# Small operations of norms, routing and one expert's share move from VectorE to GpSimd and ScalarE, with new tables of the side work

## The chip, the cores and the metric

The kernel runs on one core of one Trainium2 chip. The metric is the device time of one execution in microseconds (us), from a median of several runs. Two executions of this kernel differ by about 0.1%.

## The reference, cut to what matters

Sixteen sequences of 256 tokens of 128 channels go through one block: a norm with modulation, a Mamba layer in both directions, a gated residual, a second norm with modulation, eight experts of which each token takes two, and a second gated residual.

```python
h = layernorm(x) * (1 + ca) + sa
x = x + ga * 0.5 * (mamba_f(h) + flip(mamba_b(flip(h))))
h = layernorm(x) * (1 + cb) + sb
x = x + gb * ffn(h)
# mamba: state 16 for each of 256 channels, step by step over the 256 tokens
h = h * exp(d_t * A) + (d_t * u_t) * B_t;   y_t = sum_n h * C_t
# ffn
top2, idx = top_k(h @ router_w.T, 2);  w = softmax(top2)
out = sum_j w[j] * (gelu(h @ w1[idx[j]]) @ w2[idx[j]])
```

sa, ca, ga, sb, cb and gb come per sequence from a small product; |ga| and |gb| are held at 0.25 or more.

## The kernel before

**Tiling.** A chunk is two sequences (CB = 2), 512 tokens; there are NCH = 8 chunks. Iteration i of the main loop scans chunk i forwards (steps 0 to 15, one for each of the 16 states) and backwards (steps 16 to 31), and carries beside it the rest of chunk i - 1 (residual, second norm, routing, experts) and the preparation of chunk i + 1. Iteration 0 has nothing behind it. Iteration 7 has nothing to prepare, works its backward half by sequences, and the experts of its own chunk follow in a tail. Iterations 2 to 6 are one loop in the program.

**A step.** ScalarE writes `decay` = exp(delta * A) into PSUM, in a ring of two (L805). GpSimd writes `drive` = du * B into SBUF, in a ring of four (L1417). VectorE runs the scan, `state`, from both (L1094), and after every even scan one product `hc` = state * C for the two states before (L1105). TensorE adds the hc up in PSUM (`nsum`), two at each even step. SyncE's queue loads the rows of B and C, in rings of four.

**Side work.** All else stands in tables that are written out, from which each engine reads what it does behind which step: PE_SIDE, ACT_SIDE, DVE_SIDE, POOL_SIDE and SP_SIDE, and tables with LAST for iteration 7. An engine works strictly in this order, and each piece waits for what it needs. The pieces that matter here: `ln1` and `res` with the second norm's statistics (VectorE, L1077, L1127, L1084), their last three operations `norm_terms` (L1068), `root` for 1/sqrt (GpSimd, L1375), `xn1`, `xn2`, `mod1`, `mod2` (ScalarE: normalise and modulate), `router` and `hid0a` to `hid7b` (TensorE), `routeA` and `routeB` (VectorE, L1133, L1153), `gapexp`, `raw` and `gelu` (ScalarE), `eo0` to `eo7` (TensorE), `comb0` to `comb7` (VectorE, L1168: acc is set or added to, four instructions each), `finish` (GpSimd, L1438: gate and second residual). TensorE's side work goes through two PSUM banks, "0" and "1", the figure behind the slash in PE_SIDE; a use waits until the one before it in its bank was read.

**Functions of ScalarE.** Exp, silu, ln and gelu come from different tables, so a group of another function between two decays costs a table load ahead of it and one behind it.

**BESIDE** gives a step of GpSimd a rule: with the number b, the drive of step s waits until the hc of all steps before s - b is done (L1417), so that it starts right behind an hc. Steps without an entry wait for their buffers only.

**Semaphores.** ROOT and ROUTE count the increments of root and of routing per iteration. `routed` holds GpSimd back until VectorE has written the weights wexp.

Of the kernel before, what the change touches and what calls it, by code (L numbers as in the profile page):

```python
# [1534 lines left out]
```

## Time and profile before

| what | value |
|---|---|
| median of 3 runs | 1221.33 us (1220.71 to 1222.34) |
| the profiled execution itself | 1223.07 us |
| its span, first to last instruction | 1221.3 us |
| busy: VectorE, TensorE, ScalarE, GpSimd | 1048.1, 949.6, 889.4, 752.5 us |
| hc by all iterations | 316.8 us in 120, and 20.3 in 8 of the last half iteration |
| scans | 581.5 us in 256 |
| idle of VectorE before scans | 84.9 us |

Times of instructions are from one profiled execution. Busy time counts instructions; waiting is not in it, but an instruction that has begun and is held up by another engine counts as busy for all of its time. L12 is line 12 of the kernel. An arrow names who ended an idle time.

### The profile page before, as it was taken

What the parts mean: (1) busy time and instruction counts of PE and PEld (TensorE: products, weight loads), DVE (VectorE), ACT (ScalarE), POOL (GpSimd) and SP (SyncE); (2) the same over time, 40 slices, a digit from 0 to 9 for tenths busy, and PEclk for the clock granted to TensorE, in tenths of its full rate; (3) what the DMA queues carried; (4) which work ended last, traced back from release to release, by engine and by line L of the source; (5) the groups of instructions that cost most, each with busy time, mean ns of one, the idle gap of its engine ahead of it and who ended that gap; (6) DMA issues with size and microseconds to landing.
All of it is one profiled execution on the core that took longest, in us unless ns stands there. A gap on an engine that the chain in (4) does not pass through costs nothing. (4 is left out here: it accounts for less than half of the span.)

```text
span 1221.3 us, 16818 instructions
## 1 busy us (share of the span) xinstructions
PE 949.6 (78%) x5128; PEld 705.3 (58%) x5128; DVE 1048.1 (86%) x1057; ACT 889.4 (73%) x1321; POOL 752.5 (62%) x360
## 2 busy tenths in 40 slices
PE   6666658788767887778787887779877797875778
PEld 4455455557546564556656575466645575564567
DVE  1799899899889889898898998898898988898954
ACT  5775647969678786879779686788868696785533
POOL 0576675756776577567667567765775676584610
PEclk9778869799989999799897999898987998988879
DMA  4343343335343445333443354443443343443300
GB/s 166 120 130 117 124 144 124 112 95 174 122 115 134 119 118 142 105 127 128 124 131 113 97 168 122 115 130 121 124 134 109 125 137 105 136 127 112 102 9 10
DMA packets 82521, 145.59 MB, mean 119 GB/s; under 512 B 8880, under 2 KB 17328, under 8 KB 82352
## 3 DMA queue, kind: packets, MB, share of 16 engines
q1 hardware_dynamic: 82480, 145.08, 39.4%
q8 instruction: 21, 0.34, 0.1%
q14 instruction: 20, 0.16, 0.0%
...
## 5 line engine op out<-in xcount | busy, mean ns | idle before, releaser
L1434 POOL TENSOR_TENSOR drive<-du,b_sb 128x1024 f32<-128x1024 f32 x240 | 616.9, 2597 | 319.7 <-DVE hc L1117 282.2
L1102 DVE TENSOR_TENSOR_SCAN state<-decay,drive 128x1024 f32<-128x1024 f32 x256 | 581.5, 2279 | 84.9 <-ACT decay L827 57.7
L827 ACT ACTIVATE decay<-delta,amat 128x510 f32<-128x510 f32 x480 | 309.3, 680 | 91.7 <-DVE state L1102 90.4
L455 PE MATMUL yT<-wt,hc 128*128 128x128 f32 x1920 | 265.6, 299 | 72.9 <-DVE hc L1117 72.8
L1117 DVE TENSOR_TENSOR hc<-state,c_sb 128x2048 f32<-128x2048 f32 x120 | 316.8, 2640 | 0.7 <-DMA c_sb<-bc_rows 0.5
L455 PEld LDWEIGHTS yT<-wt,hc 128*128 128x128 f32 x1920 | 244.7, 156 | 104.6 <-DVE hc L1117 77.7
L553 PE MATMUL bank<-h2T,wt 128*128 128x512 f32 x224 | 128.4, 688 | 49.6 <-ACT hT L750 24.6
L404 PE MATMUL bank<-hT,wconv 128*128 128x512 f32 x256 | 129.1, 656 | 13.3 <-ACT u L756 10.9
L559 PE MATMUL bank<-wt,g 128*128 128x128 f32 x896 | 116.7, 289 | 24.2 <-ACT g L887 19.9
L559 PEld LDWEIGHTS bank<-wt,g 128*128 128x128 f32 x896 | 111.3, 203 | 38.1 <-ACT g L887 27.8
L827 ACT ACT_TABLE_LOAD x77 | 98.8, 1283 | 1.4
L404 PEld LDWEIGHTS bank<-hT,wconv 128*128 128x128 f32 x256 | 52.6, 214 | 75.0 <-issue 59.0
L553 PEld LDWEIGHTS bank<-h2T,wt 128*128 128x128 f32 x224 | 38.6, 209 | 83.6 <-ACT hT L750 26.3
L877 ACT COPY g<-bank 128x512 f32<-128x512 f32 x56 | 32.4, 580 | 51.5 <-PE bank L553 51.5
L1415 POOL TENSOR_TENSOR du<-delta,u 128x1024 f32<-128x1024 f32 x15 | 35.3, 2355 | 53.9 <-ACT delta L791 48.9
L1181 DVE SCALAR_TENSOR_TENSOR acc<-bank,wexp,acc 128x128 f32<-128x128 f32 x196 | 54.6, 340 | 8.1 <-PE bank L559 7.5
L1429 POOL TENSOR_TENSOR drive<-du,b_sb 128x1024 f32<-128x1024 f32 x16 | 41.3, 2601 | 26.8 <-DVE hc L1112 24.3
L756 ACT ACTIVATE u<-bank,wt 128x512 f32<-128x512 f32 x32 | 21.7, 687 | 30.3 <-PE bank L404 30.1
L426 PE MATMUL bank<-dtwb,xdbl 9*128 9x256 f32 x128 | 34.0, 394 | 11.8 <-ACT sp_r L787 9.4
L412 PE MATMUL bank<-wt,hT 128*128 128x256 f32 x128 | 38.0, 431 | 2.9 <-ACT u L756 2.9
L823 ACT ACTIVATE decay<-delta,amat 128x255 f32<-128x255 f32 x64 | 26.5, 464 | 13.5 <-DVE state L1102 13.5
L437 PE MATMUL bank<-wt,sp_r 128*128 128x128 f32 x128 | 24.2, 322 | 15.6 <-ACT sp L799 8.0
...
## 6 DMA issues: line engine op xcount, KB each, us to landing
b_sb<-bc_rows SPq DMA_DIRECT2D x256, 256.0 KB, 4.1
c_sb<-bc_rows SPq DMA_DIRECT2D x256, 256.0 KB, 3.8
...
```

Source lines behind the costliest of these rows:

```text
L404: last = nc.tensor.matmul(dst, wconv[:, d, j, k * P:(k + 1) * P], hT[:, :, at:at + SEQ], start=(j == 0), stop=(j == TAPS - 1))
L412: last = nc.tensor.matmul(dst[:, h * DI:(h + 1) * DI], hT[:, b, at:at + P], inw[:, d, DI:2 * DI], start=True, stop=True)
L455: last = nc.tensor.matmul(yT[:, s, k * P:(k + 1) * P], hc[:, n % HB, k, s * P:(s + 1) * P], ident, start=False, stop=(n == NS - 1 and k == ...
L553: nc.tensor.matmul(dst, w1[:, e, k * P:(k + 1) * P], h2T[:], start=True, stop=True).then_inc(h_full, 1)
L559: mm = nc.tensor.matmul(dst[:, s * DM:(s + 1) * DM], g[:, e % GB, k, s * P:(s + 1) * P], w2[:, e, k, :], start=(k == 0), stop=(k == KF - 1))
L827: nc.scalar.activation(seqs(decay, r)[:, k, :, here], delta[:, d, k, :].rearrange("p (b t) -> p b t", b=CB)[:, :, here], ACT.Exp, scale=am ...
L1102: nc.vector.tensor_tensor_scan(state[:, n % SB, :][:, rng], decay[:, n % DRING, :][:, rng], drive[:, r, :][:, rng], 0.0, ALU.mult, ALU.add ...
L1117: nc.vector.tensor_tensor(hc[:, n % HB:n % HB + 2], state[:, n % SB:n % SB + 2, :].rearrange("p j (k c) -> p j k c", k=ND), c_sb[:, n % CR ...
L1181: nc.vector.scalar_tensor_tensor(out=acc[:, s, :], in0=part, scalar=wexp[:, s, e:e + 1], in1=acc[:, s, :], op0=ALU.mult, op1=ALU.add).then ...
L1415: nc.gpsimd.tensor_tensor(du[:, d], delta[:, d], u[:, d], ALU.mult).then_inc(du_done, 1)
L1429: nc.gpsimd.tensor_tensor(pairs(drive, r), du[:, d, :, b * SEQ:(b + 1) * SEQ].unsqueeze(1) .to_broadcast([P, 2, ND, SEQ]), b_sb[:, r, :].r ...
L1434: nc.gpsimd.tensor_tensor(seqs(drive, r), du[:, d].rearrange("p k (b t) -> p k b t", b=CB), b_sb[:, r, :].rearrange("p (b t) -> p b t", b= ...
```

## The change

1. `norm_terms` goes. `root` on GpSimd computes var, varh and mneg itself, ahead of the pow; ROOT is 9. It stands behind step 8 instead of 9.
2. `routeA` and `routeB` become `route` (VectorE, step 10), which ends with the indices, and `recip` (step 14). GpSimd gets `gap` (step 12) and `weigh` (step 15, behind `duB`), ScalarE the 1 + e.
3. `comb0` goes from VectorE (step 15) to ScalarE (step 16).
4. The gate rows of a chunk are copied by ScalarE (`gbnow`, step 1) to a fixed tile, from which `finish` reads.
5. An entry of BESIDE can have a "+": then the drive waits, where the step it looks back to has side work of VectorE, for the last piece of this as well.
6. All tables are new. The tail is as it was, but for its own semaphore count of root and one copy of gate rows ahead of it.

```diff
 def root(m, halves):                     # GpSimd
+    nc.gpsimd.tensor_tensor(var[:, which], mv[:, which, :, 1], eps_t[:, which], ALU.add).then_inc(root_s, 1)
+    nc.gpsimd.tensor_scalar(varh[:, which], mv[:, which, :, 1], EPS, -0.5, ALU.add, ALU.mult).then_inc(root_s, 1)
+    nc.gpsimd.tensor_scalar(mneg[:, which], mv[:, which, :, 0], -1.0, None, ALU.mult).then_inc(root_s, 1)
+    pool.wait_ge(root_s, n0 + 3)
     nc.gpsimd.tensor_tensor(rstd[:, which], var[:, which], minus_half[:, which], ALU.pow).then_inc(root_s, 1)
...
+def gaps(c):                             # GpSimd, behind step 12
+    pool.wait_ge(route_s, ROUTE * (c + 1))
+    if not first_chunk(c):
+        pool.wait_ge(gap_exp, 2 * c)
+    nc.gpsimd.tensor_tensor(gap[:], top[:, :, 1:2], top[:, :, 0:1], ALU.subtract).then_inc(gap_done, 1)
+    nc.gpsimd.tensor_copy(top_f[:], top_i[:, :, 0:2]).then_inc(pick_s, 1)
+    pool.wait_ge(pick_s, PICK * c + 1)
+    nc.gpsimd.tensor_tensor(pick[:], iota8..., top_f[:]..., ALU.subtract).then_inc(pick_s, 1)
+    pool.wait_ge(pick_s, PICK * c + 2)
+    nc.gpsimd.tensor_tensor(held_p[:], one[:], one[:], ALU.mult)
+    nc.gpsimd.tensor_scalar(pick[:], pick[:], 0.0, None, ALU.is_equal).then_inc(pick_s, 1)
+def weights(c):                          # GpSimd, behind step 15
+    pool.wait_ge(gap_exp, 2 * c + 1)
+    if not first_chunk(c):
+        pool.wait_ge(comb_s, NE * TT * c)
+    pool.wait_ge(pick_s, PICK * c + 3)
+    nc.gpsimd.tensor_tensor(pick[:, 1], pick[:, 1], gap_e[:].to_broadcast([P, TT, NE]), ALU.mult).then_inc(pick_s, 1)
+    pool.wait_ge(pick_s, PICK * c + 4)
+    nc.gpsimd.tensor_tensor(pick[:, 0], pick[:, 0], pick[:, 1], ALU.add).then_inc(pick_s, 1)
+    pool.wait_ge(pick_s, PICK * c + 5)
+    pool.wait_ge(recip_s, c + 1)
+    nc.gpsimd.tensor_tensor(wexp[:], pick[:, 0], gate[:, :, 1:2].to_broadcast([P, TT, NE]), ALU.mult).then_inc(wexp_done, 1)
 def gate_exp(c):                         # ScalarE
...
+    nc.scalar.activation(gate[:, :, 0:1], gap_e[:], ACT.Identity, bias=one[:, 0:1]).then_inc(gap_exp, 1)
+def first_share(src, c):                 # ScalarE, comb0
+    act.wait_ge(o_full, NE * c + 1)
+    act.wait_ge(wexp_done, c + 1)
+    if not first_chunk(c):
+        act.wait_ge(stored, 16 * c)
+    for s in range(TT):
+        nc.scalar.activation(acc[:, s, :], src[:, s * DM:(s + 1) * DM], ACT.Identity,
+                             scale=wexp[:, s, 0:1]).then_inc(comb_s, 1)
+def gb_of(i):                            # ScalarE, gbnow
+    c = i - 2
+    act.wait_ge(drive_done, NSTEP * i + 1)
+    nc.scalar.copy(gb_now[:], gb_rows[:, bass.ds(CB * c, CB), :]).then_inc(gb_set, 1)
+def recip(c):                            # VectorE
+    dve.wait_ge(gap_exp, 2 * (c + 1))
+    if not first_chunk(c):
+        dve.wait_ge(wexp_done, c)
+    nc.vector.reciprocal(gate[:, :, 1:2], gate[:, :, 0:1]).then_inc(recip_s, 1)
...
 def drive_step(i, t, q, d, n, head):     # GpSimd
-    beside = int(BESIDE.get(NS * d + n, "0"))
-    if beside and head > RING:
-        pool.wait_ge(hc_done, t - beside - 1)
+    rule = BESIDE.get(NS * d + n, "0")
+    if rule != "0" and head > RING:
+        pool.wait_ge(*clear_of(t, NS * d + n, i, int(rule[0]), rule[1:] == "+"))
+def clear_of(t, s, i, beside, with_side):
+    at = s - beside - 1
...
+    if with_side and pieces:
...                                      # the semaphore and count of the last piece of step at
+    return hc_done, t - beside - 1
```

The tables of iterations 0 to 6:

```diff
-PE_SIDE = {0: "convB0/1 ybB0/0 convB1/1 ybB1/0", 2: "out/0 xdB/1 attT/0 dtB0/1", 3: "dtB1/1", 4: "zB0/0", 7: "zB1/1 gr0/1 ln2T/0", 8: "ln1T/1", 9: "hid0a/1 router/1 hid0b/0 deB0/1 deB1/0 gr1/1 hid1a/1", 10: "hid1b/1 eo0/0", 12: "gr2/1 eo1/1 hid2a/0", 16: "hid2b/1 gr3/1 ybF0/0 ...", 18: "xdF/0", 20: "hid3a/0 hid3b/1", 22: "dtF0/1 dtF1/0", 23: "eo2/1 eo3/0 hid4a/1 ...", 24: "eo4/1", 26: "eo5/0 deF0/1 deF1/0 hid6a/1 ... eo6/1 eo7/0"}
+PE_SIDE = {0: "convB0/1 ybB0/0 convB1/1 ybB1/0", 1: "out/0 xdB/1 attT/0 dtB0/1 dtB1/0", 2: "zB0/0", 5: "zB1/1 ln2T/1", 7: "ln1T/0", 9: "gr0/0 hid0a/1 router/0 hid0b/0 deB0/1 deB1/0 gr1/0", 10: "hid1a/1", 11: "hid1b/0", 12: "eo0/0 eo1/1 gr2/0 hid2a/0", 16: "gr3/1 hid2b/1 ybF0/0 ...", 17: "xdF/1 hid3a/0", 18: "hid3b/1", 21: "dtF0/1 dtF1/0", 22: "eo2/1 eo3/0 hid4a/1 ...", 25: "eo4/1", 26: "eo5/0 deF0/1 deF1/0 hid6a/1 ... eo6/1 eo7/0"}
-ACT_SIDE = {3: "uB0 yB0", 4: "uB1 yB1", 6: "att xdB dtB0", 7: "dtB1", 8: "xn2 spBexp", 9: "zB0 zB1 xn1", 10: "mod2", 11: "gr0 mod1", 12: "raw0a spBadd spBln uDB raw0b", 13: "gapexp deB0", 14: "deB1 gr1 gelu0 gelu1a", 16: "gelu1b", 18: "raw2a raw2b", 19: "gr2 yF0 yF1", 20: "gr3", 21: "uF0 uF1 zF0 zF1", 23: "xdF gelu2 gelu3a gelu3b", 24: "dtF0", 25: "dtF1 spFexp spFadd", 27: "raw4a raw4b gelu4 gelu5a gelu5b", 28: "uDF spFln", 30: "deF0 deF1 raw6a raw6b gelu6 gelu7a gelu7b"}
+ACT_SIDE = {1: "gbnow", 3: "uB0", 4: "yB0 uB1 yB1", 6: "att xdB dtB0 dtB1", 7: "spBexp", 8: "xn2", 9: "zB0 zB1", 10: "xn1", 11: "mod2 mod1 uDB gr0", 12: "raw0a spBadd raw0b spBln", 13: "deB0 gapexp", 14: "deB1 gr1 gelu0 gelu1a gelu1b", 16: "gr2 comb0", 18: "raw2a gr3 raw2b", 19: "yF0 gelu2 yF1", 21: "uF0 uF1 zF0 zF1", 23: "xdF gelu3a gelu3b", 24: "dtF0 dtF1", 25: "spFexp", 26: "spFadd", 27: "uDF raw4a raw4b gelu4 gelu5a gelu5b", 29: "spFln", 30: "deF0", 31: "deF1 raw6a raw6b gelu6 gelu7a gelu7b"}
-DVE_SIDE = {5: "ln1 res", 11: "routeA", 13: "routeB", 15: "comb0", 16: "comb1", 24: "comb2", 25: "comb3", 27: "comb4", 28: "comb5", 31: "comb6 comb7"}
+DVE_SIDE = {3: "ln1", 5: "res", 10: "route", 14: "recip", 16: "comb1", 25: "comb2 comb3", 27: "comb4", 28: "comb5", 31: "comb6 comb7"}
-POOL_SIDE = {4: "finish", 9: "root", 15: "routed duB", 30: "duF"}
+POOL_SIDE = {5: "finish", 8: "root", 12: "gap", 15: "duB weigh", 31: "duF"}
-BESIDE = {0: "3", 1: "3", 3: "3", 4: "3", 5: "2", 6: "3", 7: "3", 10: "2", 11: "3", 12: "3", 15: "3", 16: "3", 17: "2", 18: "3", 19: "2", 20: "1", 21: "3", 22: "1", 23: "3", 24: "1", 25: "3", 26: "2", 27: "3", 31: "2"}
+BESIDE = {0: "2+", 1: "2", 2: "3+", 3: "2", 4: "3", 5: "3+", 6: "1", 7: "2", 8: "3", 9: "2", 11: "3+", 12: "2", 13: "2", 14: "3+", 16: "1+", 18: "2+", 19: "2", 20: "1+", 22: "1+", 23: "2", 24: "3", 26: "1", 28: "1", 31: "3"}
-SP_SIDE = {2: "x_in", 6: "x1", 9: "store", 11: "rowsB", 24: "rowsF"}
+SP_SIDE = {5: "x_in", 7: "x1 store", 10: "rowsB", 24: "rowsF"}
```

gr0 to gr3 run in iteration 0 only.

## Rows read from the trace of the kernel before

**Rows 1.** The page, part 1: busy us (share of the span) xinstructions.

```profile
PE 949.6 (78%) x5128; PEld 705.3 (58%) x5128; DVE 1048.1 (86%) x1057; ACT 889.4 (73%) x1321; POOL 752.5 (62%) x360
```

**Rows 2.** Busy time by stretch: length, then us (x instructions) of PE, PEld, DVE, ACT, POOL.

```profile
41.00:173.80 132.80, 84.37 (x444) 65.27 (x444) 123.32 (x61) 84.12 (x126) 93.18 (x41) 0.78 0.44 132
...
885.30:1027.50 142.20, 114.42 (x630) 84.27 (x628) 127.60 (x130) 110.98 (x161) 94.96 (x43) 0.90 0.42 124
1027.50:1166.00 138.50, 100.74 (x517) 74.01 (x518) 127.59 (x120) 94.17 (x162) 85.26 (x45) 0.86 0.39 113
```

**Rows 3.** Grouped instructions of VectorE, 458.6 to 600.8: busy us, mean ns | idle before.

```profile
L1102 DVE TENSOR_TENSOR_SCAN state<-decay,drive 128x1024 f32<-128x1024 f32 x32 | 72.7, 2279 | 11.2 <-ACT decay L827 7.5 <-ACT decay L816 3.4 <-POOL drive L1434 0.3
L1117 DVE TENSOR_TENSOR hc<-state,c_sb 128x2048 f32<-128x2048 f32 x16 | 41.1, 2566 | 0.0
...
L1179 DVE TENSOR_SCALAR acc<-bank,wexp 128x128 f32<-128x128 f32 x4 | 1.1, 331 | 0.0
```

**Rows 4.** Timeline of VectorE, one middle iteration: start us, us, what [idle before it].

```profile
480.29 2.28 DVE L1102 TENSOR_TENSOR_SCAN state<-decay,drive 128x1024 f32<-128x1024 f32 x1
...
486.63 0.86 DVE L1073 TENSOR_SCALAR var<-mv 128x8 f32<-128x8 f32 x1
...
487.55 2.27 DVE L1102 TENSOR_TENSOR_SCAN state<-decay,drive 128x1024 f32<-128x1024 f32 x1
489.75 2.26 DVE L1117 TENSOR_TENSOR hc<-state,c_sb 128x2048 f32<-128x2048 f32 x1
...
504.47 2.29 DVE L1102 TENSOR_TENSOR_SCAN state<-decay,drive 128x1024 f32<-128x1024 f32 x1 [3.69 <-ACT decay L827]
...
513.43 0.15 DVE L1145 TENSOR_TENSOR gap<-top 128x4 f32<-128x4 f32 x1
...
514.01 2.29 DVE L1102 TENSOR_TENSOR_SCAN state<-decay,drive 128x1024 f32<-128x1024 f32 x1
...
520.60 0.41 DVE L1156 TENSOR_SCALAR gate<-gap_e 128x4 f32<-128x4 f32 x1
...
521.04 0.18 DVE L1161 RECIPROCAL gate<-gate 128x4 f32<-128x4 f32 x1
...
521.62 2.29 DVE L1102 TENSOR_TENSOR_SCAN state<-decay,drive 128x1024 f32<-128x1024 f32 x1
...
563.05 2.29 DVE L1102 TENSOR_TENSOR_SCAN state<-decay,drive 128x1024 f32<-128x1024 f32 x1 [1.41 <-ACT decay L827]
...
596.46 2.29 DVE L1102 TENSOR_TENSOR_SCAN state<-decay,drive 128x1024 f32<-128x1024 f32 x1 [3.36 <-ACT decay L816]
```

**Rows 5.** Timeline of GpSimd, same iteration.

```profile
489.89 2.19 POOL L1387 TENSOR_TENSOR newton<-newton,varh 128x8 f32<-128x8 f32 x1
...
492.72 0.20 POOL L1393 TENSOR_TENSOR shift<-mneg,rstd 128x8 f32<-128x8 f32 x1
498.72 13.64 POOL L1434 TENSOR_TENSOR drive<-du,b_sb 128x1024 f32<-128x1024 f32 x5 [5.79 <-DVE hc L1117]
```

**Rows 6.** Timeline of ScalarE, same iteration.

```profile
493.04 1.65 ACT L858 ACTIVATE xn<-x,shift,rstd 128x128 f32<-128x128 f32 x4 [1.88 <-POOL shift L1393]
...
500.02 1.65 ACT L742 ACTIVATE xn<-x_in,shift,rstd 128x128 f32<-128x128 f32 x4 [0.80 <-PE bank L393]
501.69 1.28 ACT L827 ACT_TABLE_LOAD   x1
...
504.22 1.00 ACT L865 ACTIVATE h2T<-bank,mods 128x256 f32<-128x256 f32 x2
...
524.38 1.30 ACT L827 ACTIVATE decay<-delta,amat 128x510 f32<-128x510 f32 x2
```

**Rows 7.** Timeline of TensorE, same iteration.

```profile
507.40 2.07 PE L553 MATMUL bank<-h2T,wt 128*128 128x512 f32 x2 [4.27 <-ACT hT L750]
510.23 1.88 PE L548 MATMUL bank<-wt,h2T 128*128 128x8 f32 x8 [0.76 <-ACT g L877]
```

**Rows 8.** Timeline of VectorE, iteration 0.

```profile
64.02 2.33 DVE L1075 TENSOR_SCALAR mneg<-mv 128x4 f32<-128x4 f32 x1
```

More of the change, by code:

```diff
@@ L65 @@
+ACT_LAST = {1: "gbnow", 3: "uB0", 4: "yB0 uB1 yB1", 6: "att xdB dtB0 dtB1", 7: "spBexp", 8: "xn2", 9: "zB0 zB1", 10: "spBadd", 11: "mod2 uDB", 12: "raw0a raw0b spBln", 13: "deB0 deB1 gapexp", 14: "gelu0 gelu1a gelu1b", 16: "comb0", 17: "raw2a raw2b", 18: "yF0", 20: "gelu2 yF1 gelu3a", 21: "gelu3b", 24: "raw4a", 26: "raw4b gelu4 gelu5a gelu5b", 27: "ty0", 29: "tatt0 raw6a", 30: "raw6b", 31: "txn0 gelu6 gelu7a gelu7b tmod0"}
 DVE_PRE_LAST = {1: "gateB", 17: "gateF", 25: "tgate0"}
-DVE_LAST = {5: "res", 11: "routeA", 13: "routeB", 15: "comb0", 16: "comb1", 22: "comb2 comb3", 27: "comb4 comb5", 28: "tres0", 31: "comb6 comb7 tra0"}
@@ L67 @@
-POOL_LAST = {4: "finish", 9: "root", 15: "routed duB", 31: "troot0"}
+DVE_LAST = {5: "res", 10: "route", 14: "recip", 16: "comb1", 21: "comb2", 22: "comb3", 26: "comb4", 28: "comb5", 29: "tres0", 31: "comb6 tra0 comb7"}
+POOL_LAST = {5: "finish", 8: "root", 12: "gap", 15: "duB", 16: "weigh", 31: "troot0"}
 FFN = [f"hid{e}{h}" for e in range(NE) for h in "ab"] + [f"eo{e}" for e in range(NE)]
-AFTER = ("routed ybB0 ybB1 out attT ln2T router yB0 yB1 att xn2 mod2 gapexp gateB res routeA routeB x1".split() + FFN
+AFTER = ("gbnow gap weigh ybB0 ybB1 out attT ln2T router yB0 yB1 att xn2 mod2 gapexp gateB res route recip x1".split() + FFN
@@ L969, in side @@
                     gate_exp(c)
+                elif piece == "gbnow":
+                    if not (isinstance(i, int) and i < 2):
+                        gb_of(i)
+                elif piece == "comb0":
+                    first_share(bank[dict(LAST_ORDER if first_chunk(i - LC) else PE_ORDER)["eo0"]], c)
                 elif piece.startswith("gr"):
@@ L1033, in _ @@
             iteration(1, ONCE)
+            act.wait_ge(gb_s, BATCH // 4)
             with act.Fori(2, NCH - 1) as i:
@@ L1184, in _ @@
+                for s in range(TT):
+                    nc.vector.scalar_tensor_tensor(out=acc[:, s, :], in0=src[:, s * DM:(s + 1) * DM],
+                                                   scalar=wexp[:, s, e:e + 1], in1=acc[:, s, :], op0=ALU.mult,
+                                                   op1=ALU.add).then_inc(comb_s, 1)
             bank_of, last_bank_of = dict(PE_ORDER), dict(LAST_ORDER)
@@ L1293, in side @@
                     norm2(i + 1, also=not first_chunk(i - NCH + 1))
-                elif piece == "routeA":
-                    route_a(bank[(last_bank_of if first_chunk(i - LC) else bank_of)["router"]], c)
-                elif piece == "routeB":
-                    route_b(c)
+                elif piece == "route":
+                    route(bank[(last_bank_of if first_chunk(i - LC) else bank_of)["router"]], c)
+                elif piece == "recip":
+                    recip(c)
                 else:
```

144 lines of the change are left out of this document (67 added, 77 removed).

## The prediction

> **What bounds the kernel now.** The busy line of the page comes first: VectorE is busy 86% of the span, ScalarE 73%, GpSimd 62% [rows 1]. That is an average, so the next view is the table of stretches, cut at the scan of step 0 of each iteration [rows 2]. Of the middle iterations one row stands for six (173.8 to 1027.5), which repeat to 0.4 us: 142.2 us each, of which VectorE is busy some 128. Before them stands iteration 0 (132.8 us), behind them iteration 7 (138.5 us) and a tail (1221.3 - 1166.0 = 55.3 us). Nine tenths of VectorE's time in a middle iteration is work; the gain has to come from there or from its 13 us of idle.
>
> The grouped instructions of one middle iteration say of what the work consists [rows 3]: 32 scans, 72.7 us, which never vary; 16 products hc, 41.1 us; the expert shares, the norms, the routing. An hc that nothing disturbs takes 2.26 [rows 4], so 16 of them are 36.2 us, and 41.1 - 36.2 = 4.9 us are lost in them. The rows of GpSimd show where: five drives in a row take 13.64 [rows 5], while two scans and an hc take 2.2 + 2.2 + 2.2 us, so an hc meets a running drive and waits for its end, and the next drive waits for the hc. In the same way a GpSimd product of 8 elements, 0.20 us by itself, took 2.19 when an hc began beside it at 489.75 [rows 4, 5]. Scans and expert shares (one operand in PSUM) show no such lengthening.
>
> The same group gives VectorE's idle: 11.2 us before scans, nearly all of it for a decay of ScalarE [rows 3]. Single cases are 3.69 before the scan of step 10, 1.41 before that of step 24, and 3.36 before that of step 31 [rows 4]. So two things alternate as the bound: VectorE's own work, and ScalarE's bursts (a GELU group between two table loads) that make a decay late; between them nothing else counts for more than 1.2 us.
>
> **The change part by part, for one middle iteration.** Durations are those of the profiled execution.
>
> (a) Norm terms. var, varh and mneg leave VectorE. From the start of var to the next scan is 487.55 - 486.63 = 0.92 us [rows 4], where var itself waited 0.7 us behind a drive; without that they cost 0.3. I take 0.6. On GpSimd they are three operations of about 0.28 us pitch, 0.8 us in front of the pow. xn2 waits for that chain (it ended at 492.92 [rows 5], xn2 began at 493.04 [rows 6]). root stands one step earlier, behind drive 8, and drives 6, 7, 8 now go together behind hc 4 (7 us), so I get xn2 at 13.1 us after hc 4's end instead of 12.8: no gain, no loss.
>
> (b) gap, top_f and the comparison: 514.01 - 513.43 = 0.58 us saved [rows 4]. On GpSimd they are four 8-to-64-element operations and a one-element one. No row shows a small GpSimd operation of 64 elements; it lies between 0.20 (8 elements) and 2.73 (1024, 13.64/5) [rows 5]; by elements 0.2 + 56/1016 x 2.5 = 0.34. All five: 1.5 us (1 to 2.5, or up to 2.2 more if an hc falls in). They hold up drive 13 until the route is done.
>
> (c) Route B: 521.62 - 520.60 = 1.02 us, of which the reciprocal, 0.18, stays [rows 4]: 0.84 saved. The exponent's partner (1 + e) goes to ScalarE, well under the 0.5 us that one 128x256 of mod2 takes (504.22, [rows 6]); three operations go to GpSimd behind duB.
>
> (d) Expert 0's share: four instructions, 1.1 us busy, 1.02 elapsed [rows 3], go to ScalarE at step 16. There they cost as much as the four of xn, 1.65 us [rows 6]; by the 0.5 us of a 128x256 they would be 2.0 at most. The copy of the gate rows adds at most 0.5. ScalarE gets 2.3 us more, 113 of 142.
>
> VectorE's work so falls by 0.6 + 0.58 + 0.84 + 1.02 = 3.0 us (2.7 to 3.4).
>
> (e) The tables. The number of table loads per iteration stays at 22 (I counted the groups of foreign functions between decays: eleven in either table). What moves: xn1 goes behind the decay of step 10; before, it stood ahead of it with its 1.65 us and a 0.8 us wait [rows 6], so about 2.5 of the 3.69 us stall go. What is late next is the router: route now stands at step 10 on VectorE, one step earlier, and follows mod2 (ScalarE), hid0a (2.07) and router (1.88) on TensorE [rows 7]. I walk this through from hc 4's end, 480.29 [rows 4]: xn2 to 14.7, decay 9 (1.30 [rows 6]) to 15.9, the silu z group to 19.5 (a load and two silus, 2.4 us, end where xn1's wait of 0.8 begins, and a load of 1.28 follows [rows 6]), decay 10 to 20.8, xn1 to 22.4, decay 11 to 23.7, mod2 to 24.7. TensorE has sums of hc until 25 to 26, then hid0a and router: done at 28.6 to 30. VectorE has scan 10 from 20.8 and hc 10 behind it and is free at 25.2. A wait of 3.4 to 4.8 us takes the place of the stall; at step 12 before and after are level (33.5 against 33.7). From there ScalarE's chain (mod1, uD, raw0a, softplus ln, raw0b, two deB, three GELUs) brings the decay of step 15 at 45.4, against 524.38 + 1.30 - 480.29 = 45.4 before [rows 6]. So the 2 us of (a) to (c), all saved ahead of step 15, find no use as such; (d) lies behind it and counts.
>
> Behind step 15: gelu2 leaves the group at 23 (1.0 us less ahead of decay 24, of whose stall of 1.41 that much goes) for the group at 19, where VectorE has the gate and does not wait; the conv, silu group at 21 stays as it is. The GELU group of experts 6 and 7 moves from 30 to 31: the 3.36 stall before scan 31 becomes one of about 2 before comb7 and scan 0. With (d): 1.0 + 1.0 + 1.4 = 3.4.
>
> (f) The drives' rules. 4.9 us of lengthened hc are in play. I lay the drives by the new table against the scans: hc 16, which met three drives in a row, is freed (1.4), hc 12 (gap work, then drives 13 and 14, 6.2 us for a room of 4.4) and hc 28 (drives 28, 29, 30, 7 us for 5.4) meet one. 4 to 6 us again: I take nothing, with -3 to +3 kept for the range. The "+" rules act at two steps only, 14 (route) and 16 (recip).
>
> Here a rule of the skill speaks against the change. What the rows show is the 2.19 and the 13.64 above [rows 5]. The Trainium skill, Perfetto Trace Analysis, section Optimizing Scalar/DVE Operations, says that moving operations between VectorE and GpSimd might not help since they share a read port. By that sentence alone (a) and (b) would bring nothing, and only what goes to ScalarE would count.
>
> **The sum.** A middle iteration: work saved 3.0 (if it all counted), by the walk 3.4 less 0.4 for what I can't see: 3.0. Six of them 18. Iteration 7 has the routing too, but its waits are other ones: 2. Iteration 0 saves its norm terms, in which mneg alone took 2.33 behind a drive [rows 8], some 3.5 in all, and gets three drives where 4.4 us of scans stand (2.6) and root before drive 9: 0. Start and tail: no edit on their path but three small operations ahead of root(0), which end before the modulation is there; 0. Total 20. Own time of the profiled execution 1223.07 (span 1221.3): 1203.1. It lies 1.7 over the median 1221.33, so I forecast 1202 as a median. A change under 0.2%, 2.4 us, could not be told from none.
>
> **The rivals.**
>
> R1, ScalarE takes over. The saved work lies ahead of ScalarE-bound decays throughout and ScalarE has 2.3 us more. For it: 11.2 us of idle before scans, all ScalarE's [rows 3], and my own walk to step 15. Against it: ScalarE idled 31 us of 142 [rows 2]. Gain about 1 us an iteration, 6 in all, 1216. Chance 0.17.
>
> R2, the route wait comes on top: slower. The place is route at step 10. If scan 10 still starts late (xn2 is held by a longer root, its operations each blocked by hc 6 as the 2.19 was) and VectorE then stands 4 to 5 us for the router while behind it drive 13 waits for the gap work and meets hc 12 and 14 (2 us), an iteration loses 6 and saves 3.0 + 1.0. It decides once these waits exceed the 3 to 4 us that are saved. Against it: before, the router's result was there within 0.2 us of need (510.23 + 1.88 = 512.1 [rows 7]). Loss 2 x 6: 1234. Chance 0.16.
>
> R3, all counts: the work saved and the stalls removed add up, since the hc are less disturbed with the new rules (-3). 3.0 + 2.4 per iteration, 5.4 x 6 = 32: 1190. Chance 0.22.
>
> **How the numbers follow.** Forecast 0.45 (gains of 2 to 4 us an iteration, 1196 to 1210), R3 0.22, R1 0.17, R2 0.16. Range 1187 to 1224: it holds the forecast and R1 and most of R3, and leaves out half to two thirds of R2. Faster by over 0.2%: forecast and R3, and most of R1 (0.13): 0.80. Within 0.2%: 0.05. Slower: 0.15.
>
> **What would show it.** Middle period near 139 us. VectorE's busy time of it about 125. (a) to (d): no var, varh, mneg, gap, pick rows on VectorE; four acc of ScalarE near 0.4 us each; if these took 0.8, (d) is wrong. (e): the idle before scan 10 down to 1 or 2 us and a new wait of VectorE's logits for TensorE's router, 3 to 5 us; if that row is missing, the gain is larger; scan 24 with under 0.5, scan 31 with none. (f): 16 hc in 40 to 42 us; under 38 speaks for R3. GpSimd's gap work 1.5 us: above 3, R2. The forecast is wrong if the period stays at 141 or more, or if the time comes from iteration 0 or the tail.

## The result and the profile after

The changed kernel took 1175.61 us (median of 4 runs, 1173.59 to 1178.03), the kernel before 1221.02 beside it (4 runs, 1219.88 to 1222.34): ratio 0.9627, 95% interval 0.9615 to 0.9639, so 45 us faster. The forecast was 1202, the range 1187 to 1224: direction right, size less than half, result outside the range. A second set of runs of the same kernel gave 1178.71 (1172.62 to 1182.53; ratio 0.9627, interval 0.9593 to 0.966). It scatters more than the kernel before, so in what follows a difference under 4 us between two variants is not read as one.

The page of the profiled execution (1173.59 us, span 1171.8), parts 1 and 5; it answers [rows 1]:

```profile
PE 926.3 (79%) x5128; PEld 694.6 (59%) x5128; DVE 1027.9 (88%) x953; ACT 894.5 (76%) x1363; POOL 752.4 (64%) x444
...
L1119 DVE TENSOR_TENSOR_SCAN state<-decay,drive 128x1024 f32<-128x1024 f32 x256 | 579.6, 2277 | 38.4 <-ACT decay L833 25.7
...
L1134 DVE TENSOR_TENSOR hc<-state,c_sb 128x2048 f32<-128x2048 f32 x120 | 323.8, 2699 | 9.7 <-PE yT L461 9.7
...
L1174 DVE SCALAR_TENSOR_TENSOR acc<-bank,wexp,acc 128x128 f32<-128x128 f32 x196 | 54.9, 342 | 16.2 <-PE bank L565 15.9
```

VectorE's busy time fell from 1048.1 to 1027.9, by 20.2 us. The forecast gain was 20. The span fell by 49.5, so the other 29.3 us are idle time of VectorE that went: before scans it has 38.4 where it had 84.9. Half of these 46.5 us came back as waits for TensorE: 9.7 us before hc (0.7 before the change), 16.2 before the expert shares (8.1), 7.3 before the logits (none). The hc did not get shorter: 120 of them take 323.8 against 316.8.

The stretches, cut at the start of the scan of step 0 (iteration 0, one middle iteration, iteration 7, and the end from the last scan on):

```profile
41.00:166.60 125.60, 83.26 (x440) 67.83 (x441) 115.07 (x57) 83.07 (x125) 90.01 (x44) 0.80 0.45 137
442.60:579.10 136.50, 113.81 (x631) 83.45 (x630) 126.03 (x115) 111.70 (x167) 93.26 (x54) 0.91 0.44 130
988.70:1122.80 134.10, 102.25 (x538) 76.65 (x535) 122.86 (x106) 95.36 (x166) 86.79 (x56) 0.85 0.40 117
1122.80:1134.70 11.90, 9.26 (x74) 8.41 (x74) 7.74 (x23) 3.48 (x7) 4.08 (x2) 1.00 0.01 2
```

Where the 49.5 us went, by differences of such cuts. The column "before" is cut in the same way, and so differs from [rows 2], where iteration 0 ends at 173.8, 2.1 us behind the scan of step 0 (171.7), and the middle iterations are cut in near equal lengths. From scan to scan they take 144.4, 143.3, 141.5, 142.8, 142.1 and 141.6 us: they do not repeat to 0.4 us, as the prediction read.

| stretch | before | after | gain | forecast |
|---|---|---|---|---|
| iteration 0 | 130.7 | 125.6 | 5.1 | 0 |
| iterations 1 to 6 | 855.7 | 822.1 | 33.6 | 18 |
| iteration 7, to its last scan | 138.4 | 134.1 | 4.3 | 2 |
| last scan to the end | 55.6 | 49.0 | 6.6 | 0 |

The timelines of one middle iteration around the route answer [rows 4 to 7]; columns as there. VectorE:

```profile
479.28 3.63 DVE L1134 TENSOR_TENSOR hc<-state,c_sb 128x2048 f32<-128x2048 f32 x1
482.83 4.46 DVE L1119 TENSOR_TENSOR_SCAN state<-decay,drive 128x1024 f32<-128x1024 f32 x2
487.21 2.26 DVE L1134 TENSOR_TENSOR hc<-state,c_sb 128x2048 f32<-128x2048 f32 x1
489.98 0.19 DVE L1152 COPY logits<-bank 128x32 f32<-128x32 f32 x1 [0.51 <-PE bank L554]
...
491.30 4.45 DVE L1119 TENSOR_TENSOR_SCAN state<-decay,drive 128x1024 f32<-128x1024 f32 x2
495.67 4.39 DVE L1134 TENSOR_TENSOR hc<-state,c_sb 128x2048 f32<-128x2048 f32 x1
...
509.94 2.29 DVE L1119 TENSOR_TENSOR_SCAN state<-decay,drive 128x1024 f32<-128x1024 f32 x1 [0.72 <-POOL drive L1481]
```

GpSimd:

```profile
489.62 2.35 POOL L1481 TENSOR_TENSOR drive<-du,b_sb 128x1024 f32<-128x1024 f32 x1 [4.21 <-DVE hc L1134]
491.93 0.20 POOL L1397 TENSOR_TENSOR gap<-top 128x4 f32<-128x4 f32 x1
...
492.87 0.39 POOL L1405 TENSOR_SCALAR pick<-pick 128x64 f32<-128x64 f32 x1
493.24 9.04 POOL L1481 TENSOR_TENSOR drive<-du,b_sb 128x1024 f32<-128x1024 f32 x3
...
504.57 2.28 POOL L1412 TENSOR_TENSOR pick<-pick,gap_e 128x32 f32<-128x32 f32 x1
```

ScalarE:

```profile
476.27 1.65 ACT L864 ACTIVATE xn<-x,shift,rstd 128x128 f32<-128x128 f32 x4 [2.67 <-POOL shift L1391]
...
482.82 1.30 ACT L833 ACTIVATE decay<-delta,amat 128x510 f32<-128x510 f32 x2
484.06 1.63 ACT L748 ACTIVATE xn<-x_in,shift,rstd 128x128 f32<-128x128 f32 x4
...
486.82 0.99 ACT L871 ACTIVATE h2T<-bank,mods 128x256 f32<-128x256 f32 x2
...
505.45 1.30 ACT L833 ACTIVATE decay<-delta,amat 128x510 f32<-128x510 f32 x2
...
508.00 1.11 ACT L889 ACTIVATE acc<-bank,wexp 128x128 f32<-128x128 f32 x4
```

TensorE:

```profile
488.13 1.02 PE L559 MATMUL bank<-h2T,wt 128*128 128x512 f32 x2
488.99 0.95 PE L554 MATMUL bank<-wt,h2T 128*128 128x8 f32 x8
```

The walk of the forecast can be laid on these. hc 4 ended at 463.06. xn2 began 13.2 us later (forecast 13.1), decay 10 was done at 21.1 (20.8), mod2 at 24.7 (24.7), TensorE began hid0a at 25.1 (25 to 26). Up to here ScalarE and TensorE are within half a microsecond of the walk. Then router ended at 26.9 instead of 28.6 to 30, because hid0a and router took 1.02 and 0.95 us, not 2.07 and 1.88 as in [rows 7]. On VectorE scan 10 began at 22.0 in place of 20.8, not for its decay but because hc 8 took 3.63 us beside a drive that ran until 480.77 (row 479.28; row 482.83 is scans 9 and 10), so VectorE was free at 26.4, not 25.2. The wait at the logits was 0.51 us here, 7.3 us in all seven iterations that route, 1.8 at the longest; forecast: 3.4 to 4.8 each. The decay of step 15 was done at 43.7 (row 505.45), not at 45.4.

### The profile page after: what moved, and what is told of

Read it like the earlier page. It is cut to its first block and busy times, and to the rows that moved or that the text cites. A ratio compares the mean times of both kernels' runs of the same rounds, so it can differ in the third digit from the quotient of the medians.

```text
span 1171.8 us, 16894 instructions
## 1 busy us (share of the span) xinstructions
PE 926.3 (79%) x5128; PEld 694.6 (59%) x5128; DVE 1027.9 (88%) x953; ACT 894.5 (76%) x1363; POOL 752.4 (64%) x444
## 5 line engine op out<-in xcount | busy, mean ns | idle before, releaser
L1481 POOL TENSOR_TENSOR drive<-du,b_sb 128x1024 f32<-128x1024 f32 x240 | 587.2, 2470 | 314.3 <-DVE hc L1134 263.5
L1119 DVE TENSOR_TENSOR_SCAN state<-decay,drive 128x1024 f32<-128x1024 f32 x256 | 579.6, 2277 | 38.4 <-ACT decay L833 25.7
L1134 DVE TENSOR_TENSOR hc<-state,c_sb 128x2048 f32<-128x2048 f32 x120 | 323.8, 2699 | 9.7 <-PE yT L461 9.7
L461 PEld LDWEIGHTS yT<-wt,hc 128*128 128x128 f32 x1920 | 248.6, 157 | 82.0 <-DVE hc L1134 52.6
L559 PE MATMUL bank<-h2T,wt 128*128 128x512 f32 x224 | 125.4, 669 | 39.4 <-DVE acc L1174 22.6
L410 PE MATMUL bank<-hT,wconv 128*128 128x512 f32 x256 | 126.8, 646 | 10.9 <-ACT u L762 10.9
L565 PE MATMUL bank<-wt,g 128*128 128x128 f32 x896 | 109.7, 280 | 13.0 <-ACT g L911 12.4
L565 PEld LDWEIGHTS bank<-wt,g 128*128 128x128 f32 x896 | 105.1, 195 | 21.6 <-ACT g L911 20.5
L559 PEld LDWEIGHTS bank<-h2T,wt 128*128 128x128 f32 x224 | 38.6, 205 | 81.0 <-DVE acc L1174 29.2
L1174 DVE SCALAR_TENSOR_TENSOR acc<-bank,wexp,acc 128x128 f32<-128x128 f32 x196 | 54.9, 342 | 16.2 <-PE bank L565 15.9
L399 PE MATMUL bank<-wt,xn 128*128 128x128 f32 x60 | 14.9, 396 | 52.5 <-ACT szT L768 45.0
L1476 POOL TENSOR_TENSOR drive<-du,b_sb 128x1024 f32<-128x1024 f32 x16 | 39.4, 2483 | 26.5 <-DVE hc L1129 21.8
L399 PEld LDWEIGHTS bank<-wt,xn 128*128 128x128 f32 x60 | 10.3, 204 | 56.3 <-ACT szT L768 47.8
```

What stands on the lines that cost most here:

```text
L410: last = nc.tensor.matmul(dst, wconv[:, d, j, k * P:(k + 1) * P], hT[:, :, at:at + SEQ], start=(j == 0), stop=(j == TAPS - 1))
L461: last = nc.tensor.matmul(yT[:, s, k * P:(k + 1) * P], hc[:, n % HB, k, s * P:(s + 1) * P], ident, start=False, stop=(n == NS - 1 and k == ...
L559: nc.tensor.matmul(dst, w1[:, e, k * P:(k + 1) * P], h2T[:], start=True, stop=True).then_inc(h_full, 1)
L565: mm = nc.tensor.matmul(dst[:, s * DM:(s + 1) * DM], g[:, e % GB, k, s * P:(s + 1) * P], w2[:, e, k, :], start=(k == 0), stop=(k == KF - 1))
L1119: nc.vector.tensor_tensor_scan(state[:, n % SB, :][:, rng], decay[:, n % DRING, :][:, rng], drive[:, r, :][:, rng], 0.0, ALU.mult, ALU.add ...
L1134: nc.vector.tensor_tensor(hc[:, n % HB:n % HB + 2], state[:, n % SB:n % SB + 2, :].rearrange("p j (k c) -> p j k c", k=ND), c_sb[:, n % CR ...
```

## Experiments

Unless it is said otherwise, each is the changed kernel with one edit. Periods are of iterations 2 to 5 in the profiled execution: 142.4 us before, 137.1 after, and 137.7 in a second profile of the changed kernel, so differences of half a microsecond are within scatter. "Over the changed kernel" is counted from both of its medians, 1175.61 and 1178.71.

### What the moved work is worth, and what the tables

**Expert 0's share back on VectorE**, with the rule of drive 18 as it stands.

```diff
-ACT_SIDE 16: "gr2 comb0"
+ACT_SIDE 16: "gr2"
-DVE_SIDE 16: "comb1"
+DVE_SIDE 15: "comb0", 16: "comb1"
```

> The changed kernel with expert 0's share back on VectorE (step 15). Theory A, VectorE's work behind scan 15 counts in full: 1.02 us in each of seven iterations, 1175.6 + 7 = 1183. Rival B, ScalarE sets the pace of this stretch and is glad of the 1.1 us: 1175 or less.

Measured: 1193.32 (ratio 0.9775, interval 0.9757 to 0.9794). Both theories missed, by 10 us and more. The row of VectorE behind scan 16 shows what else had come in:

```profile
517.89 4.30 DVE L1134 TENSOR_TENSOR hc<-state,c_sb 128x2048 f32<-128x2048 f32 x1
```

hc 16 took 2.27 in the changed kernel. The rule of step 18 is "2+": it looks back to step 15 and waits for VectorE's side work there. In the changed kernel there is none; here there is the share, so the drive waited for the share *instead of* hc 16, started earlier and held hc 16 up. The edit had changed two things.

**The same, with drive 18's rule "2".**

> The changed kernel with expert 0's share back on VectorE at step 15, and the rule of drive 18 without its plus. In the run before with the share on VectorE (1193.3 us) drive 18 looked back to step 15, found the share there and waited for it in place of hc 16; hc 16 then took 4.33 us instead of 2.27. Theory A (the share is worth its own work and little more, the rest was this rule): hc 16 back under 2.6 us, time 1182 us (1180 to 1185), 6 us over the changed kernel. Theory B (the share itself costs 17 us on VectorE, the rule has nothing to do with it): 1190 to 1195 us.

Measured: 1178.47 (1176.65 to 1180.19), ratio 0.9644, interval 0.9623 to 0.9665. Beside it, in the same batch, the changed kernel gave 1178.71. Theory B fell, and A was too high as well (1180 to 1185): the share's own 1.02 us are worth nothing that can be told. VectorE's timeline, the same place:

```profile
512.87 1.10 DVE L1181 TENSOR_SCALAR acc<-bank,wexp 128x128 f32<-128x128 f32 x4
513.89 2.28 DVE L1119 TENSOR_TENSOR_SCAN state<-decay,drive 128x1024 f32<-128x1024 f32 x1
516.08 2.27 DVE L1134 TENSOR_TENSOR hc<-state,c_sb 128x2048 f32<-128x2048 f32 x1
```

With the share on VectorE scan 16 follows it without a gap; in the changed kernel scan 16 waits 0.72 us for its drive (row 509.94 above), since `weigh` on GpSimd took 2.28 us for 32 elements beside hc 14 (row 504.57). Behind it both kernels wait for ScalarE's decay at scan 22, 2.31 and 2.06 us. By scan 22 they stand level (92.3 and 92.2 us into the iteration), and the period is 137.1 in both.

**Norm terms back on VectorE** (`norm_terms` with ROOT 6, and its counts).

> The changed kernel with var, varh and mneg back on VectorE, and root without them. Theory A: 0.3 us per iteration without a drive beside them, up to 0.9 with one, and 0.3 to 3.5 in iteration 0: plus 3 to 9, 1181. Rival B, work moved between VectorE and GpSimd costs there what it saves here: 1175.6 within 1.

Measured: 1178.51, ratio 0.9649, interval 0.9633 to 0.9665: 3 us over the first median and none over the second, so it cannot be told from the changed kernel's own scatter, and the two theories are not decided. From scan 5 to scan 6 it is 7.2 us with the terms between them and 5.1 without, but without them hc 6 waits 0.79 us for TensorE, scan 10 waits 0.75 for ScalarE, and hc 8 is longer (3.73, against 3.35): the period is 137.0 with them and 137.1 without.

**Routing back on VectorE** (`route_a` at step 10 with gap, top_f and pick; `route_b` at step 14 with all of the weights).

> The changed kernel with the gap, the comparison and the weights back on VectorE (steps 10 and 14), the 1 + e too. Theory A: 0.58 + 0.84 us in seven iterations, less what the lengthened hc 12 gets back (it meets the drives that the gap work delayed, 2 us): plus 2 to 10, 1181. Rival B, the lock makes it a wash: 1175.6. If the hc 12 is freed altogether (2 us x 7 against 1.4 x 7): 1171.

Measured: 1189.57, ratio 0.974, interval 0.9722 to 0.9758, 11 to 14 us over the changed kernel. Of the moves this one alone can be measured, and by the medians theory A, too, put it too low. Not all of it is shown to be the routing's: the period is 138.2, 0.5 to 1.1 us over the changed kernel's two profiles, which makes 4 to 8 us in seven iterations, and iteration 0, which routes nothing, took 129.4 us (125.6 and 128.5). The edit also moves what two rules with a "+" look at, as in the first run, but here that costs next to nothing: drive 14 waits 0.16 us for pick, and scan 16 waits 0.41 us for its drive in the mean, against 0.80.

**The tables alone**: all three back on VectorE, new tables kept.

> The changed kernel with all three groups of operations back on VectorE: of the change only the tables, the rules and the gate rows' copy are left. Theory A, both halves matter: 1175.6 + 7 + 5 + 5 = 1193 (1188 to 1200), so that the tables alone give about 28 of the 45 us. Rival C, the moved work gives nearly all: 1215 or more. Rival D, the tables give nearly all: 1180 or less.

Measured: 1201.35 (0.9823, 0.98 to 0.9846). It lies 1.4 us above theory A's range and has the fault of the first run (hc 16 at 4.01). **The same with drive 18's rule "2":**

> The new tables with all work on VectorE as it was, and the rule of drive 18 without its plus. Theory A (the tables alone bring over half of the gain; the run before, 1201.3 us, was held up by drive 18's rule on hc 16, 4.01 us there): 1187 to 1193 us, middle period 138.5 to 139.2 us. Theory B (the tables alone bring 20 of 45 us and the moved work the rest): 1198 to 1202 us.

Measured: 1191.56 (1188.87 to 1192.49), ratio 0.9751, interval 0.9735 to 0.9767; period 138.7. Theory A holds: 30.0 of the gain come from the tables and rules, 13 to 16 from the moved work. These are differences of medians; the moves one by one gave 0 to 3 (share), 0 to 3 (norm terms) and 11 to 14 (routing). Grouped VectorE instructions of its middle iteration, columns as in [rows 3]:

```profile
L1130 DVE TENSOR_TENSOR_SCAN state<-decay,drive 128x1024 f32<-128x1024 f32 x33 | 74.6, 2276 | 2.8 <-ACT decay L833 2.8
L1145 DVE TENSOR_TENSOR hc<-state,c_sb 128x2048 f32<-128x2048 f32 x16 | 39.1, 2441 | 0.0
...
L1177 DVE TENSOR_TENSOR pick<-wt,top_f 128x64 f32<-128x64 f32 x1 | 2.3, 2258 | 0.0
L1101 DVE TENSOR_SCALAR var<-mv 128x8 f32<-128x8 f32 x1 | 2.2, 2249 | 0.1
```

and GpSimd and VectorE at that pick:

```profile
495.29 4.66 POOL L1483 TENSOR_TENSOR drive<-du,b_sb 128x1024 f32<-128x1024 f32 x2 [4.20 <-DVE hc L1145]
500.12 2.37 POOL L1483 TENSOR_TENSOR drive<-du,b_sb 128x1024 f32<-128x1024 f32 x1 [0.16 <-DVE pick L1177]
```

```profile
496.76 0.90 DVE L1173 TENSOR_TENSOR gap<-top 128x4 f32<-128x4 f32 x1
...
497.78 2.26 DVE L1177 TENSOR_TENSOR pick<-wt,top_f 128x64 f32<-128x64 f32 x1
```

Before the change the first gap was 0.15 us (513.43 in [rows 4]) and no drive ran then. At the new place, step 10, two drives run from 495.29 to 499.95, and gap and pick, 4 and 64 elements a partition, take 0.90 and 2.26 us; pick ends when the drives do. Moved to GpSimd the five operations take 1.3 us (491.93 to 493.26 above) and VectorE goes straight on to scan 11. So at the new place the same operations cost more than in the trace of before. With the routing on VectorE scan 11 starts 2.3 us later in its iteration than in the changed kernel (51.0 and 48.7). Over half of this comes back at hc 12, which with the routing on GpSimd meets three drives and takes 4.39, not 2.6. What is left, 0.5 to 1.1 us of the period, is not more than the durations of before said (0.58 + 0.84).

The Trainium skill, SBUF — State Buffer, section Who interferes with whom, has this as an exclusive lock: a VectorE instruction with two SBUF inputs, or a `tensor_scalar` in a two-port mode, contends with a GpSimd instruction that reads SBUF, and the later one is blocked for the whole of the first. The trace agrees: pick and var at 2.26 and 2.25 us beside a drive, and the scans, one of whose inputs is in PSUM, at 2.28 always.

### Rules of the drives

**Old rules, new tables otherwise.**

> The changed kernel with the old table of drives' rules (24 entries, none with a plus). Theory A, rules have to fit the order of the side work: hc are lengthened by some 2 us more in an iteration, 1175.6 + 12 = 1188 (1181 to 1196). Rival B, the rules are worth nothing, as the forecast took them: 1175.6 within 2. The sum of the hc's lengthening tells it apart: 52 us in the changed kernel, 65 or more by A.

Measured: 1181.2 (0.9658, 0.9634 to 0.9683), 2.5 to 5.6 us over the changed kernel, at the lower end of theory A's range. The lengthening of all hc rose from 55 to 67 us, as A said, but these 12 us cost under half of that in time. **Drives 10 and 14 bound tighter**, meant to free hc 12 of its 2.1 us:

```diff
-BESIDE 11: "3+", 14: "3+"
+BESIDE 10: "1", 11: "3+", 14: "1"
```

> The changed kernel with two entries of the rules changed: drive 10 waits for hc 8 and drive 14 for hc 12 (10: 1, 14: 1 instead of none and 3+). Theory A, hc 8 (3.73) and hc 12 (4.13) lose their lengthening of 1.5 and 1.9 us, a scan waits 0.2 for its drive in return: 3.0 x 7 = 20 at most; hc 14 and 16 then meet drives that come later, half of it goes: 1165 (1157 to 1174). Rival B, ScalarE's chain to the decay of step 15 or the wait for the router takes all of it: 1173 to 1178.

Measured: 1187.56 (0.9708, 0.9674 to 0.9741), slower than the changed kernel by 9 to 12 us; both theories missed. hc 12 was freed (2.27), but hc 14 then took 3.30 in the mean and scans 15 and 16 waited 0.73 and 1.29 us for drives that came late. What the rule took from one hc came back in the next one and as late drives.

### Places of single pieces

**xn1 behind decay 10 in the kernel before**: ACT_SIDE 9: "zB0 zB1", 10: "xn1 mod2".

> The kernel before with one edit: xn1 behind the decay of step 10 instead of ahead of it. Theory A, the stall of 3.6 us before scan 10 falls to about 1 and the gain is kept: 6 x 2.4 = 14, 1207. Rival B, ScalarE's chain to the decay of step 15 is as long as before, and what scan 10 gains is waited for at routeA, scan 12 or scan 15: 1218 to 1222.

Measured: 1213.67 (0.9938, 0.9919 to 0.9957). The first theory was 7 us too low, the second over 4 us too high. VectorE's rows:

```profile
496.75 2.29 DVE L1102 TENSOR_TENSOR_SCAN state<-decay,drive 128x1024 f32<-128x1024 f32 x1 [1.23 <-ACT decay L827]
...
505.96 0.19 DVE L1135 COPY logits<-bank 128x32 f32<-128x32 f32 x1 [1.17 <-PE bank L548]
```

The stall of 3.69 [rows 4] fell to 1.23 as forecast, and 1.17 came back as a wait for the router: the trade that the walk had described, at a third of the price or less. Per iteration it gains 1.5 us.

**route one step later**: DVE_SIDE 11 instead of 10.

> The changed kernel with route behind step 11 instead of 10. Theory A, the wait of 1.0 us for the router goes and the gap work comes 2.2 us later: drives 13 and 14 wait for it and hc 12 and 14 meet them: 1175.6 + 0 to 8. Rival B, the router's wait was a net loss of 1.0 x 7: 1169.

Measured: 1189.42 (0.9731, 0.9714 to 0.9747). Both theories missed: taking the wait of 1.0 us away costs 11 to 14 us. Routing's results come later, and scans 15 and 16 wait 1.39 and 1.20 us; the period is 138.2, and iteration 0 was long here too (129.2). The edit changed two things again: the rule "3+" of drive 14 looks back to step 10, finds no piece there, and waits for hc 10 alone. Which of the two costs the time is not shown. **gelu2 back in the group at 23.**

> The changed kernel with gelu2 back in the group at step 23. Theory A, the forecast's term: decay 24 comes 1.0 us later, scan 24 waits 0.9 to 1.4 us in six iterations, the wait before scan 20 goes (0.4): plus 3 to 6, 1180. Rival B, eo2 and eo3 come later too and comb2, comb3 at step 25 wait for them: plus 10 or more. Rival C, nothing: 1175.6 within 2.

Measured: 1180.55 (0.9665, 0.964 to 0.969), 2 to 5 us over the changed kernel, as theory A had it but at the edge of scatter; scan 24 waits 0.63 us again. **TensorE's router ahead of the sum of hc 8:**

> The changed kernel with hid0a and router ahead of the sum of hc 6 and 7 on TensorE instead of behind it. They then follow an idle time of TensorE of 1 to 2 us instead of 1.9 us of work. Theory A, behind idle time the granted clock is the low one: hid0a 2.07 and router 1.88 as in the kernel before, logits some 2 us later, plus 1 to 2 us an iteration: 1182 to 1188. Rival B, only the order matters: hid0a 1.0, router 0.95, logits at the same time within 0.5 us: 1175 within 3.

Measured: 1176.85 (0.9624, 0.96 to 0.9649), no difference in the median. Inside the profiled execution both theories are met. Over its seven iterations hid0a took 1.02 to 2.00 and router 0.95 to 1.72 us, though nothing in them changed: at a granted clock of 0.50 to 0.64 in three iterations, 0.77 to 1.00 in the others. One of either kind, TensorE and VectorE at the logits:

```profile
625.97 1.10 PE L559 MATMUL bank<-h2T,wt 128*128 128x512 f32 x2 [1.29 <-ACT h2T L871]
...
627.93 0.19 DVE L1152 COPY logits<-bank 128x32 f32<-128x32 f32 x1 [0.44 <-PE bank L554]
...
764.17 2.00 PE L559 MATMUL bank<-h2T,wt 128*128 128x512 f32 x2 [1.56 <-ACT h2T L871]
...
767.71 0.19 DVE L1152 COPY logits<-bank 128x32 f32<-128x32 f32 x1 [2.73 <-PE bank L554]
```

In the three slow ones the logits waited 2.3 to 2.7 us, scan 15 began 47.0 to 47.1 us behind hc 4, and the iteration took 139.3 to 139.9 us. In the three others of iterations 1 to 6 it was 0.4 to 1.3, 43.7 to 45.3 and 135.5 to 138.8. So within one program the level of the clock at these two matmuls goes with some 2 us of an iteration. **ln1T early in the kernel before** (from PE_SIDE 8 to 7), so that TensorE doesn't wait 4.27 us ahead of hid0a [rows 7]:

> The kernel before with one edit: ln1T one step earlier on TensorE, so that the sum of hc 6 and 7 falls between it and hid0a, into what was 4.3 us of waiting. Theory A: hid0a takes 1.0 to 1.1 instead of 2.07, router 0.95 instead of 1.88, for TensorE comes from work; the time hardly moves, since VectorE did not wait for the router: 1217 to 1222. Rival B, the clock does not depend on this order: 2.07 and 1.88 stay.

Measured: 1225.02 (1.0016, 0.9999 to 1.0033), 3 us over theory A's range but not told from the kernel before. TensorE:

```profile
508.33 1.12 PE L553 MATMUL bank<-h2T,wt 128*128 128x512 f32 x2 [1.54 <-ACT hT L750]
510.21 1.88 PE L548 MATMUL bank<-wt,h2T 128*128 128x8 f32 x8 [0.76 <-ACT g L877]
```

hid0a at half its time, router at the old one. The granted clock was 1.00 from 508.3 to 509.5 and 0.50 from 510.2 to 512.1 in this trace. In the kernel before and in the changed one, over both matmuls (PEclk is the number after GpSimd's busy time), first before, then after:

```profile
507.40:512.00 4.60, 3.84 (x11) 2.27 (x11) 4.60 (x2) 3.52 (x5) 4.60 (x2) 0.50 0.15 49
```

```profile
488.10:489.90 1.80, 1.80 (x12) 1.27 (x10) 1.37 (x1) 1.80 (x5) 0.28 (x1) 1.00 1.00 166
```

So the two durations of [rows 7] were read at 1.2 GHz, and the changed kernel runs them at 2.4, in all seven iterations of both of its profiles. Before, TensorE stood idle for 4.27 us ahead of them; after, it comes straight from a sum. That it is this idleness is an inference. In iterations 1 to 6 of the kernel before, hid0a came behind 3.2 to 5.0 us of idle time and ran at 0.50 to 0.63; in the changed kernel it came behind none and ran at 1.00. In the last two runs it came behind 1.0 to 1.6 us, and both levels occur; in the last one router stayed at the low level in six iterations of seven. So idle time goes with the level but does not settle it alone.

### Iteration 7, the tail and iteration 0

**Old tables for iteration 7** (PE_LAST, ACT_LAST, DVE_LAST, POOL_LAST; comb0 and the new pieces kept in them).

> The changed kernel with the old tables for iteration 7 (gap, weigh, recip, comb0 and gbnow at the new steps, all else as before). Theory A, the 6.7 us that the tail gained come from where the last GELU group, eo6, eo7 and the last hc stand to each other: the time from the last scan to the end goes from 49 back to 54 to 56 us, 1175.6 + 6 = 1182. Rival B, they come from less work ahead of it: 49 to 50 us stay, 1176.

Measured: 1189.25 (1188.55 to 1190.08), ratio 0.9733, interval 0.9717 to 0.9749. That is 11 to 14 us over the changed kernel, more than theory A gave. From the last scan to the end it took 56.3 us in this run, as before the change (55.6). Iteration 7 up to its last scan took 141.1, where the changed kernel has 134.1 and 133.4, but the kernel before only 138.4. So the new rules, which hold for this iteration too, or the new pieces do not fit the old tables; which of them is not shown. By these lengths nearly 3 of the 11 to 14 us (an estimate, 141.1 less 138.4) are this misfit, and the LAST tables are worth that much less than the run says. TensorE at the start of the tail, first the kernel before:

```profile
1165.78 3.67 PE L467 MATMUL yT<-wt,hc 128*128 128x128 f32 x16 [1.18 <-DVE hc L1112]
1169.24 4.54 PE L559 MATMUL bank<-wt,g 128*128 128x128 f32 x32
```

and the changed one:

```profile
1122.95 1.96 PE L473 MATMUL yT<-wt,hc 128*128 128x128 f32 x16
1125.00 2.05 PE L565 MATMUL bank<-wt,g 128*128 128x128 f32 x16
...
1127.26 2.03 PE L565 MATMUL bank<-wt,g 128*128 128x128 f32 x16
```

The same sixteen matmuls of the sum take 3.67 and 1.96. The clock by stretch, before:

```profile
1165.60:1183.60 18.00, 12.99 (x73) 12.53 (x74) 9.38 (x23) 3.53 (x5) 2.52 (x2) 0.69 0.04 15
```

against 1.00 in the row 1122.80:1134.70 after, and 0.69 again with the old LAST tables. Ahead of it, in the last 27 us of the scans, TensorE was busy 17.8 us before and 20.2 after. Why the level changed is not shown beyond that, and it is not the same in every execution: in the second profile of the changed kernel these 27 us had 18.5 us of work, the 18 us behind them a clock of 0.89, and the tail took 50.9 us, not 49.0. In the tail nothing hides TensorE, so a clock level is seen in the time: from the start of the last scan to that of the last hc it is 11.96 us before, 7.56 and 9.48 in the two profiles of the changed kernel, and 12.39 with the old LAST tables.

**The changed kernel once more**, for iteration 0.

> The changed kernel once more, nothing edited, beside the two others. Theory A (iteration 0 is 125.6 us long because of the change): 125.6 us within 0.5 in this profile too, time 1175.6 us within 2. Theory B (iteration 0 varies by some 3 us between executions of one program, as it did between programs that don't differ in it): its length comes out anywhere from 125 to 129 us, and the time within 3 us of 1175.6.

Measured: 1178.71; iteration 0 took 128.5 us, not 125.6, so theory A fell and B holds for the length (its 3 us for the time were just passed). One place where the two executions differ is late in the iteration, GpSimd of this execution, a wait for the rows of B:

```profile
136.55 2.36 POOL L1481 TENSOR_TENSOR drive<-du,b_sb 128x1024 f32<-128x1024 f32 x1 [3.63 <-DMA b_sb<-bc_rows]
```

where the first execution waited 2.53. Fourteen profiles, of the changed kernel and its variants, can be compared. In four this wait was 2.2 to 2.5 us, and iteration 0 took 125.6 to 126.3. In nine it was 3.4 to 3.9, and iteration 0 took 127.1 to 129.4, but 126.4 with the router ahead of the sum. With the old rules there is no such wait, and it took 128.6 us. The kernel before has none either. So the two go together in most profiles, and the wait is not shown to be the cause; what makes the rows late in some executions stays open, and of the 5.1 us only 2.2 were seen in both profiles of the changed kernel.

## Why the prediction was wrong

**Right.** The walk up to mod2. The new wait is where it was put, on the logits. gap work 1.3 us (1.5), hc 12 the one that is hit (4.13 in the mean), hc 16 freed, stalls at scans 24 and 31 gone. ScalarE's share cost 1.11 us (1.65). VectorE's work came out near the forecast in part by luck: 3.0 us in each of seven iterations that route, 21, was forecast and 20.2 measured, but the hc took 7.7 us more (337.1 to 344.8 for all 128), so that the side work alone fell by some 28.

**The step that failed first is the price of the route wait** in (e), 3.4 to 4.8 us. It took two durations, 2.07 and 1.88, from a stretch at a granted clock of 0.50, as if they were the matmuls' own. At the other level they are 2.0 us shorter in sum, and VectorE came 1.2 us later than the walk had it, so the wait was 1.0 in the mean. From hc 4's end to step 12 the changed kernel takes 30.4 us here and 29.2 to 31.1 in its seven iterations, where the walk had 33.5, "level" with the 33.7 of before. The same walk let ScalarE's chain bring the decay of step 15 at 45.4, as before, so that (a) to (c) found no use; it came at 43.7. Counted from the scan of step 0, scan 15 starts 2.9 us earlier than in the kernel before (mean of iterations 2 to 5), where the forecast had nothing. Behind it 2.4 us are gained, where the forecast had 3.4. So 33.6 of the 49.5 us came from the middle iterations, against 18. That the clock's level has this effect is borne out by the run with the router ahead of the sum, where both levels occur; how much of the 2.9 us is the clock's and how much the new order's is not separated.

**The second is a sum over stages that were not walked.** Iteration 7 and the tail were put at 2 us with "its waits are other ones" and "no edit on their path". They gave 10.9 (9.7 by the second profile): iteration 7 works from tables of its own, all of them new, and these set what TensorE does ahead of the tail. The clock of that stretch, 0.69, stood in the trace of before, and the forecast made no use of it. Iteration 0, put at 0, gave 2 to 5.

**(d) was wrong in kind.** The share was counted at its full 1.02 us, because it lies behind the last wait of the walk. Its removal is worth nothing that can be told: waits at scans 16 and 22 take it up. Of the moves that were thought to find no use, the norm terms' found none, and the routing's is the one that pays.

**(f)** stood at nothing, and lengthened hc rose by some 8 us in all (47.4 to 55.1); right within its bounds. R3 came nearest in time (1190) but its reason, less disturbed hc, is not what happened. The forecast's own terms gave 1201.3, and 1202 was written. R1 and R2 fell: ScalarE's stalls became fewer with more work on it, and the wait on top was too small.

The Trainium skill, Perfetto Trace Analysis, section Optimizing Scalar/DVE Operations, says that moves between VectorE and GpSimd might not help; by that sentence alone, the prediction added, only what goes to ScalarE would count. The runs agree for the norm terms, which brought nothing that can be told, and not for the rest: the share, on ScalarE, brought nothing, and the routing, mostly on GpSimd, 11 to 14 us by the medians. The rows show why the routing is an exception: on VectorE pick waited behind a drive (2.26 us), on GpSimd it stood between two drives (0.39 us for the second of its two operations, row 492.87).
